# Four transformer blocks on one core: the first block's values projected once, and new step orders in the first and the last block

**Profile.** One profiled execution on the slowest core, in us unless ns is written; L12 is line 12 of the kernel. 1 busy time (PEld: TensorE's weight loads), 2 busy tenths in 40 slices (PEclk: granted clock), 3 DMA queues, 4 the chain that ended last, 5 costly groups with the idle time before them and its releaser, 6 DMA issues. The chain is left out here.

```text
span 4165.4 us, 79657 instructions
## 1 busy us (share of the span) xinstructions
PE 3618.3 (87%) x30240; PEld 3130.8 (75%) x30240; DVE 2521.9 (61%) x4217; ACT 1534.5 (37%) x2753; POOL 1250.8 (30%) x1155
## 2 busy tenths in 40 slices
PE   5888884888887599999999999999999996888886
PEld 4777762555554599998999989999899995676765
DVE  5666643777776355556555565555655554777676
ACT  2433331333333233334333343334333332444443
POOL 1222213656565222222222222222222221333333
PEclk9999997999999799999999999999999998999998
DMA  3111111000000211012101210111110012111110
GB/s 93 38 38 30 33 28 45 15 23 15 23 18 13 71 36 35 30 52 65 36 30 39 62 52 30 38 32 61 51 40 30 30 31 62 31 40 26 35 35 17
DMA packets 203559, 157.02 MB, mean 38 GB/s; under 512 B 85104, under 2 KB 198480, under 8 KB 203216
## 3 DMA queue, kind: packets, MB, share of 16 engines
q1 hardware_dynamic: 194128, 146.52, 12.0%
q10 hardware_dynamic: 9344, 9.31, 0.7%
HBM read 126.43 MB, written 29.36 MB: 37 GB/s over the span
## 5 line engine op out<-in xcount | busy, mean ns | idle before, releaser
L1644 ACT ACTIVATE x_kT<-psum,cols 128x256 f32<-128x256 f32 x512 | 214.7, 471 | 716.0 <-PE psum L1814 716.0
L1601 POOL TENSOR_TENSOR x_pn<-x_sc,x_rs 128x512 f32<-128x512 f32 x128 | 133.7, 1044 | 1000.5 <-DVE x_rs L1761 1000.5
L1905 PE MATMUL psum<-x_pT,x_v 128*128 128x128 f32 x2048 | 244.8, 278 | 71.1 <-DVE x_pT L1780 63.8
L1780 DVE COPY x_pT<-psum 64x256 f32<-64x256 f32 x256 | 108.0, 422 | 322.7 <-PE psum L1891 316.8
L1905 PEld LDWEIGHTS psum<-x_pT,x_v 128*128 128x128 f32 x2048 | 233.5, 192 | 84.9 <-issue 84.9
L1652 ACT ACTIVATE x_qT<-psum,x_bq_scaled 128x256 f32<-128x256 f32 x512 | 214.6, 471 | 165.4 <-PE psum L1814 165.4
L1746 DVE TENSOR_REDUCE x_mx<-psum 128x8 f32<-128x520 f32 x128 | 88.6, 692 | 294.1 <-PE psum L1870 294.1
L159 PE MATMUL psum<-l_wproj,l_act 128*128 128x256 f32 x1024 | 236.7, 391 | 29.7 <-ACT l_act L393 14.9
L159 PEld LDWEIGHTS psum<-l_wproj,l_act 128*128 128x128 f32 x1024 | 196.8, 195 | 72.3 <-ACT l_act L2116 24.0
L843 POOL TENSOR_TENSOR l_m<-l_rT,l_st 128x512 f32<-128x512 f32 x128 | 192.2, 1517 | 138.1 <-issue 87.3
L1814 PE MATMUL psum<-x_ctx_k_lo,x_wk_hi 128*128 128x256 f32 x1024 | 206.3, 283 | 27.8 <-POOL x_ctx_k_lo L1575 27.7
(11 more groups left out here) (268 smaller groups left out, 9227.8 us busy)
## 6 DMA issues: line engine op xcount, KB each, us to landing
l_ctxT<-in_ctxT SPq DMA_DIRECT2D x128, 128.0 KB, 2.7
x_ctxT<-in_ctxT SPq DMA_DIRECT2D x64, 256.0 KB, 2.7
scratch<-l_outt SPq DMA_DIRECT2D x32, 256.0 KB, 2.2
l_x_in<-scratch SPq DMA_DIRECT2D x32, 256.0 KB, 2.8
l_x_res<-scratch SPq DMA_DIRECT2D x32, 256.0 KB, 3.1
x_x_in<-scratch SPq DMA_DIRECT2D x32, 256.0 KB, 3.2
cross_part<-x_outt SPq DMA_DIRECT2D x32, 256.0 KB, 3.9
x_x_res<-cross_part SPq DMA_DIRECT2D x32, 256.0 KB, 3.8
```

The lines of the kernel that those rows point to most:

```text
L1601: nc.gpsimd.tensor_tensor(pn[t][:], sc[t][:, :, 0:S], rs[:, t, :].unsqueeze(2).to_broadcast([P, H, S]), ALU.mult).then_inc(p_ready, 1)
L1644: nc.scalar.activation(kT[:, h, :, 0:S], bank(PS, 4 + h // 2, [2, NB, S])[:, h % 2, :, :], ACT.Identity, bias=heads("bk", hs)[:, h:h + 1]) ...
L1905: mm = nc.tensor.matmul(bank(PS, (5, 6, 7, 0)[n], [4, P])[:, h % 4, :], v[:, t, h * HD:(h + 1) * HD], pT[t][:, h, :], start=True, stop=True)
```

**Timings so far.**

- time, median of 3 runs: 4172.41 us (4171.14 to 4188.99)
- the profiled execution's own time: 4167.18 us
- its span in the profile: 4165.4 us
- TensorE (PE) busy: 3618.3 us, 87% of the span
- VectorE (DVE) busy: 2521.9 us, 61%
- ScalarE (ACT) busy: 1534.5 us, 37%
- GpSimd (POOL) busy: 1250.8 us, 30%
- mean granted TensorE clock: 0.951
- first trips of the first stage's value projection, to its last: 37.1 to 577.0 us
- the same of the last stage: 3496.9 to 4123.0 us

**Reference program.**

```python
# first stage
x = layer_norm(hidden_states, ln1_w, ln1_b)
q = (x @ q_w + q_b).reshape(B, LQ, H, HD).transpose(0, 2, 1, 3)      # H = 16, HD = 16
k = (encoder_hidden_states @ k_w + k_b).reshape(B, LK, H, HD).transpose(0, 2, 1, 3)
v = (encoder_hidden_states @ v_w + v_b).reshape(B, LK, H, HD).transpose(0, 2, 1, 3)
scores = jnp.einsum('bhqd,bhkd->bhqk', q, k) * scale
scores = jnp.where(mask, scores, mask_value)
attn = jax.nn.softmax(scores, axis=-1)
out = jnp.einsum('bhqk,bhkd->bhqd', attn, v)
out = out.transpose(0, 2, 1, 3).reshape(B, LQ, D)
out = out @ cproj_w + cproj_b
hidden = out + residual
residual = hidden
y = layer_norm(hidden, ln2_w, ln2_b)
y = jax.nn.gelu(y @ fc_w + fc_b, approximate=True)
y = y @ proj_w + proj_b
return residual + y

# last stage: the MLP of the third block
h = _layer_norm(x, ln_mlp_scale, ln_mlp_offset)
h = jax.nn.gelu(h @ w_fc1 + b_fc1, approximate=False) @ w_fc2 + b_fc2
return x + h
# and the fourth block, 32 query heads of 8 on 8 key and value heads
q = hidden_state @ Wq + bq
k = encoder_hidden_state @ Wk + bk
v = encoder_hidden_state @ Wv + bv
...
scores = jnp.einsum('bkgld,bksd->bkgls', q, k) * scale
scores = scores + encoder_attention_mask[:, :, None, :, :]
attn = jax.nn.softmax(scores, axis=-1)
out = jnp.einsum('bkgls,bksd->bkgld', attn, v)
out = out.transpose(0, 3, 1, 2, 4).reshape(b, l, H)
out = out @ Wo + bo
x = out + hidden_state
mu = jnp.mean(x, axis=-1, keepdims=True)
var = jnp.var(x, axis=-1, keepdims=True)
return (x - mu) * jax.lax.rsqrt(var + EPS) * gamma + beta
```

**Change tried.** In the first stage the context tile is loaded once (one transfer a trip in place of four), each value projection handles 128 tokens in two matmuls where it had four, and VectorE moves the rows across the partition halves as it adds the bias. The lists of steps of all engines in the first stage and in the last get a new order; the last stage's steps themselves are unchanged (GpSimd's list there is only wrapped in another way).

```diff
--- before.py
+++ after.py
@@ -242,7 +242,7 @@
         mask_add = sb("mask_add", [P, B // 2, S])
         x_in = sb("x_in", [P, NP, D])
         x_res = sb("x_res", [P, NP, D])
-        ctxT = sb("ctxT", [P, DC, NB, 2, S])
+        ctxT = sb("ctxT", [P, DC, T])
         ln = pr.ln_tiles(sb)
         xn = sb("xn", [P, NP, D])
         hT = sb("hT", [P, DC, T])
@@ -266,7 +266,7 @@
 
         late_weights_in = sem("late_weights_in", 0)
         weights_in, mask_in, setup = sem("weights_in", 0), sem("mask_in", 0), sem("setup", 0)
-        x_loaded, ctx_loaded, res_loaded = (sem("x_loaded", 16), sem("ctx_loaded", 64),
+        x_loaded, ctx_loaded, res_loaded = (sem("x_loaded", 16), sem("ctx_loaded", 16),
                                             sem("res_loaded", 16))
         stored = sem("stored", 16)
         ln_s = pr.ln_sems(sem)
@@ -286,7 +286,7 @@
         hb_ready, out_ready = sem("hb_ready", 1), sem("out_ready", 1)
         start_counts(nc, sems)
         xv, ov = tokens(x_src), tokens(x_dst)
-        cv = dram["ctxT"].rearrange("(c p) (g b s) -> g c p b s", p=P, b=NB, s=S)
+        cv = dram["ctxT"].rearrange("(c p) (g t) -> g p c t", p=P, t=T)
 
         block = ctx.enter_context(nc.Block())
 
@@ -303,9 +303,7 @@
 
             def load_ctx(i):
                 sp.wait_ge(v_ps, 2 * i)
-                for c in range(DC):
-                    for u in range(2):
-                        sp.dma_start(ctxT[:, c, :, u, :], cv[i - 1, c]).then_inc(ctx_loaded, 16)
+                sp.dma_start(ctxT[:], cv[i - 1]).then_inc(ctx_loaded, 16)
 
             def load_res(i):
                 sp.wait_ge(xb_ready, i)
@@ -349,8 +347,9 @@
                 nc.gpsimd.tensor_tensor(hb[:], hid[:], pr.row("L0_xattn_proj_b", NP), ALU.add
                                         ).then_inc(hb_ready, 1)
 
-            pr.staggered(pool, [(0, mlp_rstd), (0, mlp_residual), (1, residual), (1, normalise(0)),
-                                (1, normalise(1)), (2, front_rstd)])
+            pr.staggered(pool, [
+                (0, residual), (0, mlp_residual), (0, mlp_rstd), (2, front_rstd),
+                (1, normalise(0)), (1, normalise(1))])
 
         @block.scalar
         def _(act_e):
@@ -396,9 +395,9 @@
                                              ).then_inc(act_ready, 1)
                 return step
 
-            pr.staggered(act_e, [(1, queries), (0, gelu(0)), (1, exps(0)), (0, gelu(1)),
-                                 (0, gelu(2)), (0, gelu(3)), (1, exps(1)), (1, turned(0)),
-                                 (1, turned(1)), (1, attended)])
+            pr.staggered(act_e, [
+                (1, queries), (0, gelu(0)), (0, gelu(1)), (0, gelu(2)), (0, gelu(3)),
+                (1, exps(0)), (1, exps(1)), (1, turned(0)), (1, turned(1)), (1, attended)])
 
         @block.vector
         def _(dve):
@@ -436,14 +435,15 @@
             def values(t):
                 def step(i):
                     dve.wait_ge(v_ps, 2 * i + t + 1)
-                    for hh in range(2):
-                        half = slice(64 * hh, 64 * hh + 64)
-                        for u in range(2):
-                            vp = bank(PS, 7 - 2 * t, [2, H // 2, 2, HD])
-                            bias = pr.rowv("L0_xattn_v_b")[half, :].rearrange(
+                    vp = bank(PS, 7 - 2 * t, [2, H // 2, 2, HD])
+                    for u in range(2):
+                        own = slice(64 * u, 64 * u + 64)
+                        for hh in range(2):
+                            half = slice(64 * hh, 64 * hh + 64)
+                            bias = pr.rowv("L0_xattn_v_b")[own, :].rearrange(
                                 "p (a h e) -> p a h e", h=2, e=HD)[:, :, hh, :]
                             nc.vector.tensor_tensor(v_blk[half, 2 * t + u, :, hh, :],
-                                                    vp[half, u, :, hh, :], bias,
+                                                    vp[own, 0, :, hh, :], bias,
                                                     ALU.add).then_inc(v_ready, 1)
                 return step
 
@@ -500,10 +500,11 @@
                 nc.vector.tensor_tensor(outt[:], bank(PS, 7, [NP, D]), hb[:], ALU.add
                                         ).then_inc(out_ready, 1)
 
-            pr.staggered(dve, [(0, mlp_norm), (1, keys), (1, values(0)), (0, mlp_weighted),
-                               (1, softmax_in(0)), (1, values(1)), (1, softmax_in(1)),
-                               (1, softmax_sum(0)), (1, softmax_sum(1)), (2, front_norm),
-                               (0, mlp_out), (2, front_weighted), (1, hidden)])
+            pr.staggered(dve, [
+                (0, mlp_norm), (1, keys), (1, values(0)), (0, mlp_weighted),
+                (1, softmax_in(0)), (1, softmax_in(1)), (2, front_norm), (1, softmax_sum(0)),
+                (1, softmax_sum(1)), (2, front_weighted), (1, values(1)), (0, mlp_out),
+                (1, hidden)])
 
         @block.tensor
         def _(pe):
@@ -513,8 +514,8 @@
             def keys(i):
                 pe.wait_ge(weights_in, 16 * 3)
                 pe.wait_ge(hid_ready, i)
-                pe.wait_ge(ctx_loaded, 64 * (i + 1))
-                pr.project_T(wk, ctxT[:, :, :, 0, :], 5, DC).then_inc(k_ps, 1)
+                pe.wait_ge(ctx_loaded, 16 * (i + 1))
+                pr.project_T(wk, ctxT, 5, DC).then_inc(k_ps, 1)
 
             def front_turn(i):
                 pe.wait_ge(ln_s.xn_ready, 2 * i + 2)
@@ -536,12 +537,10 @@
                         pe.wait_ge(k_ready, 4 * i + 4)
                     elif not first_trip(i):
                         pe.wait_ge(out_ready, i - 1)
-                    for u in range(2):
-                        b = 2 * t + u
-                        for c in range(DC):
-                            two = ctxT[:, c, b, :, :].rearrange("p u s -> p (u s)")
-                            mm = nc.tensor.matmul(bank(PS, 7 - 2 * t, [2, D])[:, u, :],
-                                                  two, wv[:, c, :], start=(c == 0), stop=(c == 1))
+                    for c in range(DC):
+                        mm = nc.tensor.matmul(bank(PS, 7 - 2 * t, [2, D])[:, 0, :],
+                                              ctxT[:, c, t * P:(t + 1) * P], wv[:, c, :],
+                                              start=(c == 0), stop=(c == 1))
                     mm.then_inc(v_ps, 1)
                 return step
 
@@ -623,11 +622,11 @@
                     pr.project_rows(act, wproj, 7, MC, [t]).then_inc(m_ps, 1)
                 return step
 
-            pr.staggered(pe, [(1, queries), (1, keys), (1, values(0)), (0, mlp_turn),
-                              (1, scores(0)), (0, mlp_up(0)), (1, values(1)), (1, scores(1)),
-                              (0, mlp_up(1)), (0, mlp_up(2)), (0, mlp_up(3)), (0, mlp_down(0)),
-                              (0, mlp_down(1)), (1, turn(0)), (1, turn(1)), (1, attend),
-                              (2, front_turn), (1, output)])
+            pr.staggered(pe, [
+                (1, queries), (1, keys), (0, mlp_turn), (1, values(0)), (1, scores(0)),
+                (1, values(1)), (0, mlp_up(0)), (1, scores(1)), (0, mlp_up(1)), (0, mlp_up(2)),
+                (0, mlp_up(3)), (0, mlp_down(0)), (0, mlp_down(1)), (2, front_turn),
+                (1, turn(0)), (1, turn(1)), (1, attend), (1, output)])
 
 
 
@@ -2069,8 +2068,9 @@
                 nc.gpsimd.tensor_tensor(outt[:], yn[:], pr.row(f"{L}beta", NP), ALU.add
                                         ).then_inc(out_ready, 1)
 
-            pr.staggered(pool, [(2, mlp_residual), (1, residual), (1, normalise(0)),
-                                (1, normalise(1)), (0, final), (3, mlp_rstd)])
+            pr.staggered(pool, [
+                (2, mlp_residual), (1, residual), (1, normalise(0)), (1, normalise(1)),
+                (0, final), (3, mlp_rstd)])
 
         @block.scalar
         def _(act_e):
@@ -2119,9 +2119,10 @@
                                              ).then_inc(act_ready, 1)
                 return step
 
-            pr.staggered(act_e, [(2, gelu(0)), (1, exps(0)), (2, gelu(1)), (2, gelu(2)),
-                                 (2, gelu(3)), (1, exps(1)), (1, turned(0)), (2, x_transposed),
-                                 (1, turned(1)), (2, queries), (1, attended)])
+            pr.staggered(act_e, [
+                (2, gelu(0)), (2, gelu(1)), (2, gelu(2)), (2, gelu(3)), (1, exps(0)),
+                (1, exps(1)), (2, x_transposed), (1, turned(0)), (2, queries), (1, turned(1)),
+                (1, attended)])
 
         @block.vector
         def _(dve):
@@ -2212,9 +2213,10 @@
                 dve.wait_ge(out_ready, i)
                 pr.ln_normalise(dve, lnf, lnf_s, y, yn, i, eps=1e-6)
 
-            pr.staggered(dve, [(1, softmax_in(0)), (1, softmax_in(1)), (1, softmax_sum(0)),
-                               (1, values), (1, softmax_sum(1)), (2, mlp_out), (2, keys),
```

(14 more changed lines are left out.)

**After the run.** Change in run time: -3.9%.

The changed kernel took 4013.57 us (median of 4 runs, 4007.92 to 4017.61) against 4171.77 us for the kernel before, measured beside it (4 runs, 4170.24 to 4188.99): a ratio of 0.9611 with a 95% interval of 0.9583 to 0.9639, 158 us less. Its profiled execution has a span of 4015.8 us, 149.6 us less than the 4165.4 us of before.

The account below looks back on a forecast made before the run. The prediction took both changed stages as bound by TensorE's own order of work with short waits. It summed 43 us and 53 us to 96 us, took 86 us of it, and predicted 4086 us, 8 in 10 between 4050 and 4130.

Parts of the forecast that it names:

- The halved value projection: First stage: eight of 16 value matmuls a trip go, removing about 2.5 us a trip from TensorE.
- GpSimd's additions out of the normalisation: First stage: bias additions leave the second normalisation, so keys, scores and MLP begin earlier, worth perhaps 1 us a trip.
- The place of front_turn: First stage: front_turn no longer fills the wait between attend and output; 0.5 to 1 us a trip given back.
- The net of the first stage: First stage: gains less the front_turn cost, about 2.7 us a trip over 16 trips, 43 us.
- The waits of the last stage: Last stage: reordering removes most waits of 2.8, 1.5 and 1.0 us; net about 3.3 us a trip, 53 us.
- The 1 to 2 us that the forecast gave back: Last stage: exponentials, sums and normalisations come later, just in time for the turns at the end of mlp_down.
- The discount of 10 us: Both stages: 86 us taken of the 96 us sum, since two softmax chains are now nearly level with TensorE.
- The rival by which the later exponentials eat the gain: Both stages: turns wait about 3 us for GpSimd's normalised scores every trip, 96 us, ending at 4176 us; no own chance.

**Why the prediction was right in direction and wrong in size.**

The main cause of the gain, 158 us, is that TensorE, the engine that bounds both changed stages, waits less for the other engines, and that with its long waits the half-speed work behind them went too: matmuls that ran at the lower of its two clock levels after a wait. The first stage took 76.0 us less, the last 79.2 us, and 57 us of this is the half-speed work. The step of the forecast that failed is its sum: it added removed matmuls and removed waits and put the slow matmuls behind the waits at nothing.

- **The half-speed work, not in the sum: 57 us.** The forecast took 96 us and lowered that to 86 us. Matmuls that lasted 3.65 us and 3.42 to 3.78 us behind a wait last 1.97 and 1.99 us in the changed kernel, with the same rows. With nothing but spare matmuls put into these waits of the kernel before, so that TensorE kept working in them, the kernel became 57 us faster (ratio 0.9863, interval 0.9844 to 0.9882), 34.8 us in the first stage and 22.7 us in the last. That is the larger part of the 72 us that the forecast missed; another 10 us is its discount. Without the 57.5 us the two stages gained 97.7 us, against the forecast's 96 us. The profile of before showed the missing term: a granted clock of 0.93 and 0.94 in the two stages, and eight matmul rows in 3.65 us in a timeline where eight take 1.89 us. The forecast used the low clock only to price the value matmuls.
- **The halved value projection, forecast at about 2.5 us a trip, 40 us: mis-sized.** With the projection done twice in the changed kernel the first stage took 12.5 us longer (629.5 us against 617.0 us). Eight more rows lengthen TensorE's work by about 1.7 us a trip, but a trip grew only from 30.70 to 31.46 us, since they filled the waits of 0.29 us for the keys and 0.47 us for the MLP's input.
- **GpSimd's additions out of the normalisation, forecast at perhaps 1 us a trip: mis-sized, and in the right place.** With these additions alone put back the first stage took 34.2 us longer, 2.1 us a trip over 16 trips. VectorE's normalisation of two instructions took 2.61 us beside them and 0.73 us without, and TensorE's wait grew from 0.26 to 2.08 us; in some trips the clock fell behind it, to 0.58 in one. The Trainium skill, "SBUF — State Buffer", section "SBUF: two separate sides", says that VectorE and GpSimd share one pair of ports as an exclusive lock, which VectorE's instructions need only in a two-port mode or with two operands in SBUF. The median of this instruction, 1346 ns before and 410 ns after, agrees with a lock: beside an addition of 1.26 to 1.31 us it lasts about as long as the addition. Which mode it runs in, no run here shows.
- **The place of front_turn, forecast to cost 0.5 to 1 us a trip: right, as far as the waits show.** The output projection waits 0.81 us for the copy of oT, where it waited 0.22 us. The place was not tried alone.
- **The net of the first stage, forecast at 2.7 us a trip: right without the clock, in part by luck.** A trip of the kernel with the spare matmuls takes 33.59 us, one of the changed kernel 30.70 us, 2.9 us less at the same clock. Eight rows fewer are about 1.7 us of it, and TensorE's listed waits sum to 3.3 us a trip where they were 4.3 us. The forecast's parts were otherwise: more for the matmuls, which it priced in part at the low clock, and less for the waits.
- **The waits of the last stage, forecast at a net 53 us: right in size.** That stage gained 79.2 us; without the 22.7 us that the spare matmuls alone brought, 56.5 us are left. The lists of waits give nearly the same: 2.8, 1.5 and 1.0 us a trip are gone, 0.7, 0.7 and 0.5 us are new, a net 3.4 us a trip or 54 us. The 1 to 2 us that the forecast gave back came true by luck: it expected them because the turns would come just in time behind the softmax, and the turns (TensorE's transposes of the softmax) don't wait; the new waits are for the MLP's normalised input, for a copy of the transposed input and for VectorE's value copy. With the first exponentials alone put back between the gelus the wait of 2.86 us was there again and the stage took 52.4 us longer, clock included. The new order of TensorE's own steps was not tried alone.
- **The discount of 10 us for softmax chains nearly level with TensorE: not called for.** In the changed kernel's lists of TensorE's waits, of both stages, the turns don't stand, nor any wait for GpSimd.
- **The rival by which the later exponentials eat the gain: didn't come.** ScalarE does both exponentials during the MLP's projection, 7.17 us long, and GpSimd's normalised scores are ready when TensorE comes to them. Its 4176 us doesn't follow from its terms either: 96 us on top of the forecast's 4086 us are 4182 us.

As a sum over the profiled spans: 57.5 us half-speed work, 12.5 us projection, 28.7 us (what is left of the first stage's 76.0) and 56.5 us shorter waits, less 5.8 us in the time-mix stage, 149.4 of 149.6 us. The 28.7 and 56.5 us are found by subtraction between kernels, so that the sum closes proves nothing by itself. The parts needn't be as large in another order: the projection is worth 12.5 us when it is undone in the changed kernel and about 1.7 us a trip when rows are counted, and the additions of GpSimd act on a wait and on the clock at once.

**What to carry to other kernels.**

When the bottleneck engine is TensorE, price a wait by the wait and by the matmuls behind it: compare the duration of the same matmuls right after the wait with their duration elsewhere, and read the granted clock of that stretch alone, since an average of 0.93 over 100 us hides a stretch at 0.51. A cheap test of whether a wait costs clock is to put spare matmuls into it; if the kernel gets faster, the order that removes the wait is worth more than the wait. Work taken off the bottleneck is worth its full time only where no wait for another engine stands ready to swallow it: here a trip lost 0.76 us where rows of about 1.7 us were added.

**What the runs showed of the hardware that was not expected.**

- A fall of the clock doesn't follow every wait of the same length. With the exponentials put back, waits of 2.86 us in two trips that follow each other were followed by 9.51 us and by 7.17 us for the same projection, so that equal trips took 40.71 and 37.88 us. With GpSimd's additions put back, a wait of 2.08 us had a granted clock of 1.00 behind it in a trip of 32.5 us and of 0.58 in one of 33.3 us. What decides it was not tried.
- The time-mix stage, which no kernel here changes, took 712.2 us in the profile of before and 718.0 us in that of the change, and in the four experiments 735.0, 724.9, 738.2 and 735.0 us; the granted clock over it was 0.91 in the first two and 0.88 to 0.90 in the others. So the same instructions differ from one execution to another by more than the 12.5 us that the value projection is worth, a reason to compare stage by stage. What makes the stage vary was not tried.
